# Where the low parts of the layer weights are made: in the first stage through DRAM, or in ten middle cycles of each layer

### What does this kernel compute?

```python
# stage 1: multi-query attention, 16 heads of 8, causal, x is (8, 512, 128)
x = x + layernorm(mqa(layernorm(x)))
# stage 2: six layers of local attention (16 heads of 64, window 32) and a gated FFN
y = x
for i in range(6):
    h = shift_tokens(y)                       # upper 64 features come from the token before
    q, k, v = split(h @ Wqkv[i], 3)           # Wqkv[i]: 128 x 3072
    q, k = rotary(l2norm(q) * q_scale[i]), rotary(l2norm(k) * k_scale[i])
    y = local_softmax(8 * q @ k.T) @ v @ Wo[i] + y
    h = ln(shift_tokens(y)) * ln_g[i] + ln_b[i]
    a, gate = split(h @ W1[i] + b1[i], 2)     # W1[i]: 128 x 682
    y = a * gelu(gate) @ W2[i] + b2[i] + y
return x + layernorm(y)
```

### Which lines change?

Splits in the first stage are now made for layer 0 alone: its Wqkv and W1 are loaded near the start, the six high parts are made after the last head's step (at steps 129 to 142) and the six low parts together at step 160 on VectorE. Nothing of them is stored to DRAM. In each of the ten middle cycles of layers 0 to 4, ScalarE rounds 384 columns of the next layer's weights into a scratch tile (HP, ahead of the first copy of attention's output), and VectorE subtracts that from the weights into in_lo (LP, ahead of the last addition of the cycle). Ten times 384 columns are all 3840 of Wqkv and the padded W1. Only the raw weights are loaded. GpSimd's four rotation-table operations for each layer in the first stage are moved from steps 5, 6, 12, 13 of a sequence to 2, 6, 10, 14.

```diff
+HIGH_AT = (129, 130, 137, 138, 141, 142)
+LOW_AT = HEADS + 2 * MQA_H
-TURN_AT = (5, 6, 12, 13)
+TURN_AT = (2, 6, 10, 14)
...
-                for i, at in enumerate(SPLIT_AT):
-                    if n == at - 4:
-                        load_split(i)
-                    if n == at + 2 and SPLITS[i][:2] != ("qkv", 0):
-                        store_split(i)
...
-                if n in SPLIT_AT:
-                    split_high(SPLIT_AT.index(n))
+                if n in HIGH_AT:
+                    split_high(HIGH_AT.index(n))
...
-                if n - 1 in SPLIT_AT:
-                    split_low(SPLIT_AT.index(n - 1))
+                if n == LOW_AT:
+                    for i in range(len(PIECES)):
+                        split_low(i)
...
+RAW = QKV + 2 * FC * P
+PARTS = (B - 1 - LAG) * HALVES
+PART_W = RAW // PARTS
...
+        if at is None and (engine, token) in (("Act", "EO:-2"), ("DVE", "XN")):
+            steps.append((("HP" if engine == "Act" else "LP",), 0, "", 0))
...
                 for k in range(2):
                     half = slice(k * QKV // 2, (k + 1) * QKV // 2)
-                    sp.dma_start(in_qkv[:, half], w["Wqkv"][one, :, half].rearrange("a k n -> (a k) n")).then_inc(qkv_loaded, 16)
-                    sp.dma_start(in_lo[:, half], kept["qkv"][one, :, half].rearrange("a k n -> (a k) n")).then_inc(qkv_loaded, 16)
...
+                elif kind == "HP":
+                    number, first = token, b * (HALVES * PART_W) + (t - LAG * HALVES) * PART_W
+                    act.wait_ge(raw_loaded, new * 64 + 64)
+                    act.wait_ge(part_low, number + (t + 1 - LAG * HALVES))
+                    copy(part_hi[:, :], in_qkv[:, bass.ds(first, PART_W)]).then_inc(part_high, 1)
...
+                elif kind == "LP":
+                    number, first = token, b * (HALVES * PART_W) + (t - LAG * HALVES) * PART_W
+                    dve.wait_ge(part_high, number + (t + 1 - LAG * HALVES))
+                    nc.vector.tensor_tensor(in_lo[:, bass.ds(first, PART_W)], in_qkv[:, bass.ds(first, PART_W)], part_hi[:, :].bitcast(F32),
+                                            ALU.subtract).then_inc(part_low, 1)
```

More of the change, by code:

```diff
@@ L126, in fills, with columns_of_piece @@
     return (3, FILLS * m), (2, FILLS * m + 1), (1, FILLS * m + 2)
[L129 to L134, removed]
+def columns_of_piece(i):
+    return slice(i * (INNER // 2), (i + 1) * (INNER // 2))
 def mqa_stage(nc, c, semaphore, weights, x_in, credits, ready, kept, of_layer, tables_in, residual):
@@ L177, in mqa_stage @@
         qs, ks = sb("a_qs", [P, DH]), sb("a_ks", [P, DH])
-        split_moved = [sem(f"split_moved{k}") for k in range(len(PIECES))]
-        split_hi, split_lo = sem("split_hi"), sem("split_lo")
+        weights_loaded, split_hi, split_lo = sem("weights_loaded"), sem("split_hi"), sem("split_lo")
         tables_loaded, turned_by, turns_stored = sem("tables_loaded"), sem("turned_by"), sem("turns_stored")
@@ L228, in _ @@
                 sp.dma_start(tables[:, k, :, :], tables_in[k].rearrange("(t p) d -> p t d", p=P)).then_inc(tables_loaded, 16)
[L230 to L246, removed]
+            for k in range(2):
+                half = slice(k * 3 * INNER // 2, (k + 1) * 3 * INNER // 2)
+                sp.dma_start(ready["in"][:, half], of_layer["Wqkv"][0, :, half]).then_inc(weights_loaded, 16)
+                sp.dma_start(ready["in"][:, 3 * INNER + k * FC * P:3 * INNER + k * FC * P + FF], of_layer["W1"][0, :, k * FF:(k + 1) * FF])\
+                    .then_inc(weights_loaded, 16)
             def load_scales(layer):
@@ L258, in _ @@
             for n, b, h in steps():
-                for i, at in enumerate(SPLIT_AT):
-                    if n == at - 4:
-                        load_split(i)
-                    if n == at + 2 and SPLITS[i][:2] != ("qkv", 0):
-                        store_split(i)
                 if batch_of(b) and b < DEPTH and h == 1:
                     load_scales(DEPTH - 1 - b)
-                if batch_of(b) and b < DEPTH - 1 and h == 14:
+                if batch_of(b) and b < DEPTH - 1 and h == 15:
                     store_turns(DEPTH - 1 - b)
@@ L271, in _ @@
                         .then_inc(stored, 16)
-            for slot in range(len(PIECES)):
-                sp.wait_ge(split_moved[slot], 32 * (len(SPLITS) // len(PIECES) - 1) + 16)
             sp.wait_ge(turns_stored, 16 * (DEPTH - 1))
@@ L700, in split_high @@
             def split_high(i):
-                kind, layer, k, slot, turn, cols = piece_of(i)
-                act.wait_ge(split_moved[slot], 32 * turn + 16)
-                copy(ready["hi"][:, cols], ready["in"][:, cols]).then_inc(split_hi, 1)
+                act.wait_ge(weights_loaded, 64)
+                copy(ready["hi"][:, columns_of_piece(i)], ready["in"][:, columns_of_piece(i)]).then_inc(split_hi, 1)
             for n, b, h in steps():
@@ L844, in split_low @@
             def split_low(i):
-                cols = piece_of(i)[-1]
+                cols = columns_of_piece(i)
                 dve.wait_ge(split_hi, i + 1)
@@ L914 @@
 LAG = 2
+RAW = QKV + 2 * FC * P
+PARTS = (B - 1 - LAG) * HALVES
+PART_W = RAW // PARTS
+assert PARTS * PART_W == RAW
 CYCLE = {
@@ L1042, in ready_weights @@
 def ready_weights(sb):
-    return {"in": sb("in_qkv", [P, QKV]), "hi": sb("qkv_hi", [P, QKV], F32R), "lo": sb("qkv_lo", [P, QKV], F32R),
+    return {"in": sb("in_qkv", [P, RAW]), "hi": sb("qkv_hi", [P, QKV], F32R), "lo": sb("qkv_lo", [P, QKV], F32R),
             "turns": sb("turns", [P, 4, TILES, DH])}
@@ L1060, in layers_stage @@
         in_qkv, qkv_hi, qkv_lo, turns = (prepared[x] for x in ("in", "hi", "lo", "turns"))
-        in_lo, in_w1, in_w1_lo = sb("in_lo", [P, QKV]), sb("in_w1", [P, 2, FC * P]), sb("in_w1_lo", [P, 2, FC * P])
+        in_lo, part_hi = sb("in_lo", [P, RAW]), sb("part_hi", [P, PART_W], F32R)
+        in_w1 = in_qkv[:, QKV:RAW].rearrange("p (k n) -> p k n", k=2)
+        in_w1_lo = in_lo[:, QKV:RAW].rearrange("p (k n) -> p k n", k=2)
         wo = sb("wo", [P, INNER // P, D])
@@ L1091, in layers_stage @@
         pool_ready = sem("pool_ready")
-        wo_loaded, qkv_loaded, w1_loaded, p_ffn = sem("wo_loaded"), sem("qkv_loaded"), sem("w1_loaded"), sem("p_ffn")
+        wo_loaded, raw_loaded, p_ffn = sem("wo_loaded"), sem("raw_loaded"), sem("p_ffn")
+        part_high, part_low = sem("part_high"), sem("part_low")
         p_qkv = {x: sem(f"p_{x}") for x in PIECES}
@@ L1168, in cycle, with middle @@
                     step(s_, t, token, when, b, layer + ahead if ahead else layer)
-            def middle(layer):
+            def middle(layer, prepare=True):
                 with eng.Fori(LAG, B - 1) as b:
                     base = eng.snap(layer * STEPS + b * HALVES)
+                    part = eng.snap(layer * PARTS + b * HALVES) if prepare and name in ("Act", "DVE") else None
                     for p in range(HALVES):
-                        cycle((base, p), b, layer)
+                        for s_, t, token, ahead in steps_of(name):
+                            if s_[0] in ("HP", "LP"):
+                                if prepare:
+                                    step(s_, p, part, (base, p), b, layer)
+                            else:
+                                step(s_, t, token, (base, p), b, layer)
             for at in range(-LEAD, HALVES * LAG):
@@ L1195, in run @@
             last_layer()
-            middle(DEPTH - 1)
+            middle(DEPTH - 1, False)
             base = (DEPTH - 1) * STEPS
@@ L1283, in ffn_weights @@
                         sp.dma_start(col[:, at:at + 1], flat(w[x][one]).rearrange("(n a) -> n a", a=1)).then_inc(p_ffn, 16)
[L1285 to L1291, removed]
             def new_layer(layer):
@@ L1297, in new_layer @@
                 sp.sem_inc(sp_ready, 1)
-                for k in range(2):
-                    half = slice(k * QKV // 2, (k + 1) * QKV // 2)
-                    sp.dma_start(in_qkv[:, half], w["Wqkv"][one, :, half].rearrange("a k n -> (a k) n")).then_inc(qkv_loaded, 16)
-                    sp.dma_start(in_lo[:, half], kept["qkv"][one, :, half].rearrange("a k n -> (a k) n")).then_inc(qkv_loaded, 16)
                 sp.wait_ge(p_w1_hi, layer + 1)
@@ L1305, in new_layer @@
                 sp.sem_inc(sp_ready, 1)
-                load_first_ffn_weights(layer + 1)
+                for k in range(2):
+                    half = slice(k * QKV // 2, (k + 1) * QKV // 2)
+                    sp.dma_start(in_qkv[:, half], w["Wqkv"][one, :, half].rearrange("a k n -> (a k) n")).then_inc(raw_loaded, 16)
+                    sp.dma_start(in_w1[:, k, 0:FF], w["W1"][one, :, k * FF:(k + 1) * FF].rearrange("a k n -> (a k) n"))\
+                        .then_inc(raw_loaded, 16)
             def last_layer():
@@ L1311, in last_layer @@
                 sp.sem_inc(sp_ready, 1)
-                sp.dma_start(in_qkv[:, :].rearrange("p (n d) -> p n d", d=D), residual[:, 0:AT_ONCE * TILES, :])\
```

(28 more changed lines are left out.)

### What did one profiled run look like?

One profiled execution on the slowest core, in us unless ns is written; L12 is line 12 of the kernel. 1 busy time (PEld: TensorE's weight loads), 2 busy tenths in 40 slices (PEclk: granted clock), 3 DMA queues, 4 the chain that ended last, 5 costly groups with the idle time before them and its releaser, 6 DMA issues.

```text
span 3324.3 us, 158297 instructions
## 1 busy us (share of the span) xinstructions
PE 3192.2 (96%) x64569; PEld 2745.6 (83%) x64570; DVE 2753.2 (83%) x5217; ACT 2758.3 (83%) x4558; POOL 2951.2 (89%) x3529
## 2 busy tenths in 40 slices
PE   6999868999999999999999999999999999999997
PEld 5666547888888888888888888888888888888886
DVE  7777667888888888888888888888888888888886
ACT  4777647888988888988888988888888888888885
POOL 6688567999999999999999999999999999999996
PEclk9999879999999999999999999999999999999999
DMA  2222112432334232333232333232342232332322
GB/s 82 85 82 67 44 47 67 119 73 67 81 82 115 73 73 67 81 85 114 72 74 67 87 78 114 72 74 71 84 123 68 71 75 71 85 96 69 76 64 77
DMA packets 179955, 263.67 MB, mean 79 GB/s; under 512 B 44296, under 2 KB 67280, under 8 KB 179664
## 3 DMA queue, kind: packets, MB, share of 16 engines
q1 hardware_dynamic: 179792, 261.98, 30.4%
HBM read 43.54 MB, written 16.78 MB: 18 GB/s over the span
## 4 chain that ended last, share of the span: by engine, by line
PE 77%; issue 4%; DVE 3%; ACT 2%; POOL 2%; POOLq 0%; DVEq 0%; ACTq 0%
PE ring L1515 11%; PE ring L1474 10%; PE ring L1524 9%; PE proj L1465 8%; PE score L1493 7%; PE proj L1466 7%; PE proj L1467 7%; PE ring L1500 4%; PE ring L1577 3%; PE ring L1568 2%; PE ring L1569 2%; PE ring L1570 2%; PE ring L1546 1%; PE ring L1552 1%; DVE sumsb L1748 1%
## 5 line engine op out<-in xcount | busy, mean ns | idle before, releaser
L1372 POOL TENSOR_TENSOR by_cos<-by_cos,by_sin 128x1024 f32<-128x1024 f32 x384 | 917.1, 2388 | 16.0 <-DVE by_sin L1744 15.8
L1378 POOL TENSOR_TENSOR by_cos<-by_cos,norms 128x1024 f32<-128x1024 f32 x384 | 731.1, 1904 | 21.2
L1742 DVE TENSOR_TENSOR by_cos<-proj,turns 128x512 f32<-128x512 f32 x768 | 522.0, 680 | 195.7 <-PE ring L1474 109.7
L1465 PE MATMUL proj<-qkv_hi,xs_hib 128*128 128x512 f32 x1152 | 533.8, 463 | 27.1 <-ACT vb L1612 11.2
L1744 DVE TENSOR_TENSOR by_sin<-proj,turns 128x512 f32<-128x512 f32 x768 | 523.0, 681 | 0.0
L1748 DVE TENSOR_REDUCE sumsb<-squares 128x16 f32<-128x1024 f32 x384 | 464.5, 1210 | 0.0
L1633 ACT ACTIVATE squares<-proj 128x512 f32<-128x512 f32 x768 | 444.2, 592 | 22.6 <-PE proj L1467 9.7
L1466 PE MATMUL proj<-qkv_lo,xs_hib 128*128 128x512 f32 x1152 | 458.2, 398 | 0.0
L1467 PE MATMUL proj<-qkv_hi,xs_lob 128*128 128x512 f32 x1152 | 457.6, 397 | 0.0
L1474 PE MATMUL ring<-ident,by_cos 128*128 128x128 f32 x3072 | 411.9, 277 | 1.2 <-issue 1.2
L1515 PEld LDWEIGHTS ring<-pTb,v_win 64*64 64x64 f32 x24576 | 380.3, 135 | 35.9 <-issue 27.2
(11 more groups left out here) (189 smaller groups left out, 7369.4 us busy)
## 6 DMA issues: line engine op xcount, KB each, us to landing
v_win<-vb SPq DMA_DIRECT2D x1152, 128.0 KB, 2.4
v_win<-vb SPq DMA_DIRECT2D x768, 64.0 KB, 2.0
in_qkv<-L_ffn_Wqkv SPq DMA_DIRECT2D x36, 256.0 KB, 3.2
qkv_low<-qkv_lo SPq DMA_DIRECT2D x30, 256.0 KB, 2.1
in_qkv<-L_ffn_Wqkv SPq DMA_DIRECT2D x10, 768.0 KB, 5.9
in_lo<-qkv_low SPq DMA_DIRECT2D x10, 768.0 KB, 7.6
wo<-L_ffn_Wo SPq DMA_DIRECT2D x12, 256.0 KB, 3.9
turns_kept<-turns SPq DMA_DIRECT2D x5, 512.0 KB, 2.7
```

The lines of the kernel that those rows point to most:

```text
L1372: nc.gpsimd.tensor_tensor(both, both, by_sin[:, j, :], ALU.add).then_inc(e[f"{w_}_added"].sem, 1)
L1378: nc.gpsimd.tensor_tensor(heads, heads, inverse, ALU.mult).then_inc(e[f"{w_}_ready"].sem, 1)
L1465: nc.tensor.matmul(out, xs_hi[:, tile], qkv_hi[:, cols], start=True, stop=False)
L1742: nc.vector.tensor_tensor(of_heads(by_cos[:, t % 2, j, cols]), heads, table(0), ALU.mult)
```

### What were the times without the change?

| stretch, us | what runs | PE busy | DVE busy | ACT busy | POOL busy | PEclk |
|---|---|---|---|---|---|---|
| 120 to 180 (60) | first stage | 55.52 | 48.39 | 44.75 | 45.87 | 1.00 |
| 240 to 300 (60) | first stage | 53.94 | 46.34 | 44.45 | 49.97 | 1.00 |
| 400 to 430 (30) | end of the first stage | 13.05 | 13.48 | 5.55 | 8.21 | 0.54 |
| 910 to 1010 (100) | layers | 98.61 | 85.98 | 87.01 | 95.05 | 1.00 |
| whole span | | 3192.2 | 2753.2 | 2758.3 | 2951.2 | |

### Did it help?

The kernel needs nearly the same time, 0.37% less.

The kernel after takes 3313.93 us (median of 12 runs, 3308.54 to 3318.37). The kernel before, run beside it, took 3324.71 us (12 runs, 3319.55 to 3332.93). The ratio is 0.9963 with a 95% interval of 0.9955 to 0.9971. Of the 3324.7 us that is 12.3 us less, with bounds of 9.6 and 15.0 us; the two medians differ by 10.8 us. The forecast was 4 us less.

The account below looks back on a forecast made before the run. It took TensorE to bound the first stage and the layers. Terms: -6 us (first stage's VectorE work), +1 (end of first stage), +1 (layers' pairs), sum -4 us, so 3318 us, with 3307 to 3328 holding it 8 times in 10.

Parts of the forecast that it names:

- The likeliest of three cases: Whole kernel against before: within 0.2% at 0.5; the others were faster by over 0.2% at 0.34, slower at 0.16.
- a quarter of the VectorE work that leaves the first stage: First stage: of 26.7 us of VectorE subtractions taken out, a quarter was put on the path, 6 us less.
- ScalarE's 24.5 us: First stage: 24.5 us of rounding copies leave ScalarE; the forecast gave them no term in its sum.
- the end of the stage: End of first stage: six subtractions in a row, 4.1 us, may outlast last turn and copy to xT; 1 us more.
- The layers, forecast as 1 us more: Middle cycles: 50 pairs fit into idle time, nothing to 0.02 us a cycle on the path; 1 us more.
- the strongest way to a slower kernel: Layers: LP makes VectorE enter the next cycle late, 0.3 us in each of 50 cycles, 15 us; about 3331 us.

### Why the forecast had the side right and the size too small

**Forecast and outcome.** The forecast was 3318 us, with 3307 to 3328 holding it 8 times in 10, and the kernel took 3313.93 us. That range holds the time of the kernel before as well. The likeliest of three cases, within 0.2% of it, at 0.5, did not come; faster by over 0.2%, at 0.34, did. That the time was missed by only 4 us is in part luck: the forecast started from 3322.21 us, and the kernel before, run beside the changed one, took 3324.71. The gain was forecast as 4 us and came out as 10.8 us by the medians, 12.3 by the ratio.

**The main cause.** In the first stage TensorE waits again and again for VectorE's row maxima, directly and through GpSimd, which negates them. The change takes 42 subtractions of weight pieces (0.686 or 0.509 us each) out from between these maxima. With the 42 subtractions alone put back into the changed kernel, five of the eight sequences of that stage (timed from the first to the sixth copy of a sequence's projected output) took 230.2 us in place of 225.1, against 231.6 us in the kernel before, and the whole kernel was at 0.9993 of the time before (0.9981 to 1.0005), where the changed kernel is at 0.9963. By the spans of the traces that is some 7 us of the path for all 42.

**That a quarter of the VectorE work that leaves the first stage is on the path: right.** The forecast put 6 of 26.7 us there, a share for which it had no row, so that it came out this near is in part luck. The trace gives 7.1 us: 0.17 us for one subtraction on the mean, 42 times. It is no fixed share: one of 512 columns cost 0.21 of its 0.686 us, one of 341 columns 0.09 of its 0.509 us. The reason given, that TensorE's weight loads wait for the maxima, is what the rows show: with the subtractions in place its wait ahead of the 512-column score product is 14.1 us in 43 times from 60 to 380 us, without them 7.7 us in 21 times.

**That ScalarE's 24.5 us cost nothing: right.** With the 42 rounding copies alone put back on ScalarE, five sequences took 225.3 us, 0.2 us more.

**The rotation tables: left out, and this is the step that failed.** The diff moved four GpSimd operations on the rotation tables for each layer from steps 5, 6, 12, 13 of a sequence to 2, 6, 10, 14, and the forecast said nothing of it, although the profile has waits of TensorE for GpSimd's query tile of 19.0 us from 60 to 380 us, longer than either wait for the maxima. With the old steps put back alone, five sequences took 1.5 us more and this wait was 17.0 us in place of 13.6: 2 to 3 us of the gain in all. At the old steps 5 and 13 a table operation of 0.74 us stands directly ahead of the negated maxima.

**The six splits of layer 0: one side counted only.** They now stand behind the last head, their six subtractions in a row. The forecast charged the end of the stage with 1 us for that, thinking that they would outlast TensorE's last transposition and the copy of it to xT by little. They cost 1.8 us. They start at 410.90 us, when that transposition is just released, and end at 414.59 us, while the copy to xT ends at 412.79. What the same six had cost among the heads was not counted; with them put back there, the heads (timed from the first to the last exponential of the first stage) took 1.5 us longer, and the layers began 6.1 us after the last copy in place of 7.8 us. By these spans the move is even; the whole times, 0.9979 of the time before with the six put back and 0.9963 without, would have it gain some microseconds.

**The layers, forecast as 1 us more: not there.** The 50 pairs of a copy on ScalarE and a subtraction on VectorE in the middle cycles took 0.514 and 0.549 us, a little more than the 0.47 and 0.51 us that the forecast scaled from the 512-column form alone. ScalarE's wait at attention's output fell from 18.4 to 14.5 us in ten cycles and VectorE's before the last addition from 7.8 to 4.2 us. Without the pairs (a kernel that leaves the low parts of layers 1 to 5 out) a layer took 469.8 us, with them 469.7 us. So the strongest way to a slower kernel, VectorE entering the next cycle late, did not come about. The kernel before had 469.4 us; as the kernel without pairs does not get back there, the pairs are not the reason for the 0.3 us, and what is stays open.

**The sum again, from the measured terms:** -7.1 (subtractions), about -2 (tables, by the time of a sequence), -1.5 and +1.8 (the six splits) make -8.8 us. With the 2.7 us that the heads show for the tables it is -9.5 us. The measured gain is 12.3 us by the ratio, at least 9.6 by its interval, and 10.8 us by the medians, so 1 to 3 us stand open. The granted clock may take up most of it: the changed kernel's twelve runs lie between 3308.54 and 3318.37 us at mean clocks of 0.987 to 0.991, the slowest at 0.987 and the fastest at 0.990. At 0.987, 0.988, 0.989 and 0.990 they took 3317.2, 3315.7, 3312.8 and 3311.4 us in the mean, and 31 further runs of the kernel before took 3327.2, 3324.0, 3323.3 and 3320.7 us at the same clocks: 8.3 to 10.5 us more, which is what the terms explain. Fifteen others of the kernel before were 9.0 to 11.9 us above, so a rest of up to 3 us stays open.

### What carries over to other kernels?

Work on a busy engine that itself waits is not free: it costs where another engine's next step stands behind it in program order. Here the longer operation cost 0.21 us and the shorter 0.09, so a few short pieces may be cheaper than long ones; no run tried that. Put such work behind the instruction that the critical engine waits for, or in a stage whose rows show an idle stretch longer than the work, as the 0.78 to 0.88 us waits here took pairs of 0.51 to 0.55 us at no measurable cost. Read a diff for every moved constant: here a line that moves four GpSimd operations was worth 2 of the 8.8 us explained.

### What did the runs show of the hardware beyond that?

TensorE's clock fell to its lower level, 1.2 GHz, where TensorE was busy less than half of the time: from 400 to 430 us its mean was 0.54 before and 0.66 after, at 13.05 and 10.72 us of busy time, and from 404 to 436 us of the kernel before it stood at 0.50. From 464 to 480 us it stood at 2.4 GHz. The gaps of the steady first stage did not bring it down: from 120 to 180 us of the kernel before it was 1.00 at 55.52 us of busy time. Kernels with nearly the same code are not granted the same clock: the layer 0 stretch from the first projection to the first rounding of q0 took 875.0 - 420.0 = 455.0 us in the changed kernel, 880.8 - 419.6 = 461.2 us in the one without the pairs, and 881.1 - 421.5 = 459.6 us in the one with ScalarE's copies put back, at mean clocks of 0.97, 0.95 and 0.96. The Trainium skill, page "TensorE: Matmul & The Clock Gate", section "What's actually happening", says that the number of matmuls that run at the low clock varies from run to run, with the phase of the activity monitor at the kernel's start. The spread of some 6 us here agrees with that; that the phase is its cause was not shown.

Transfers had no price that could be seen in the steady sequences of the first stage: it moved 84 to 89 GB/s from 60 to 240 us before and 11 to 26 after, and of the 6.5 us that five sequences gained, 5.1 came back with the subtractions alone and 1.5 with the table steps alone.
